# Causal attention: masks on the diagonal blocks only, score banks filled in pairs

## The diff under test

The mask matmul writes only the diagonal block of each head. Two jobs, one at either partition half, are filled together: both masks, then their products in turn. The waits are those of the later job of the pair. Projections and the quarters of the attention keep the order but stand behind pairs; the output matmuls come after job 7 in place of job 6.

```diff
@@ -127,7 +127,7 @@
 
         SCORE_JOBS = [(i, j) for j in (1, 2, 0) for i in range(4)]
         QK_AFTER = {1: 3, 3: 4, 5: 5, 7: 6, 9: 7}
-        V_AFTER = {0: (0,), 2: (1,), 4: (2, 3), 8: (4,), 10: (5, 6), 11: (7,)}
+        V_AFTER = {1: (0,), 3: (1,), 5: (2, 3), 9: (4,), 11: (5, 6, 7)}
 
         @block.sync
         def _(sp):
@@ -174,18 +174,24 @@
                                           start=True, stop=True)
                 mm.then_inc(s["v_done"], 1)
 
-            def score_bank(bank, mask, left, right, rows, i, j, left_late, right_late, par, done):
+            def score_banks(pair, mask, left, right, rows, j, left_late, right_late, par, done):
 
                 gs = range(4) if j == 0 else range(2 * j - 2, 2 * j)
                 width = 512 // len(gs)
-                nc.tensor.matmul(bank[:], ident_b[:], mask.unsqueeze(1).to_broadcast([128, len(gs), width]),
-                                 start=True, stop=False, skip_group_check=True)
-                at = slice(64 * (i % 2), 64 * (i % 2) + rows)
+                masked = slice(0, 128) if j == 0 or mask is mask_k else slice(128, 256)
+                diagonal = mask_k[:, 0:128] if mask is mask_k else mask_q[:, 128:256]
+                for job, i in pair:
+                    nc.tensor.matmul(banks[job % 4][:].rearrange("p (g t) -> p g t", t=width)[:, :, masked], ident_b[:],
+                                     diagonal.unsqueeze(1).to_broadcast([128, len(gs), 128]),
+                                     start=True, stop=False, skip_group_check=True)
                 for n, g in enumerate(gs):
-                    mm = nc.tensor.matmul(bank[:, width * n:width * n + width], left[at, par, 2 * g + i // 2, left_late],
-                                          right[at, par, 2 * g + i // 2, right_late], start=False, stop=n == len(gs) - 1,
-                                          skip_group_check=True)
-                mm.then_inc(s[done], 1)
+                    for job, i in pair:
+                        at = slice(64 * (i % 2), 64 * (i % 2) + rows)
+                        mm = nc.tensor.matmul(banks[job % 4][:, width * n:width * n + width], left[at, par, 2 * g + i // 2, left_late],
+                                              right[at, par, 2 * g + i // 2, right_late], start=False, stop=n == len(gs) - 1,
+                                              skip_group_check=True)
+                        if n == len(gs) - 1:
+                            mm.then_inc(s[done], 1)
 
             def scores(k, par, job):
 
@@ -197,13 +203,14 @@
                 if job == 4:
                     wait(pe, "split_ready", k, 8)
                 if job >= 4:
-                    wait(pe, "max_ready", k, jobs, job - 3)
+                    wait(pe, "max_ready", k, jobs, job - 2)
                 else:
-                    wait(pe, "pt_ready", k - 1, jobs, job + 9)
+                    wait(pe, "pt_ready", k - 1, jobs, job + 10)
+                pair = ((job, i), (job + 1, i + 1))
                 if j == 0:
-                    score_bank(banks[job % 4], mask_q[:, 128:256], qs, ks, A_ROWS, i, j, slice(0, 128), slice(0, 128), par, "s_done")
+                    score_banks(pair, mask_q, qs, ks, A_ROWS, j, slice(0, 128), slice(0, 128), par, "s_done")
                 else:
-                    score_bank(banks[job % 4], mask_q[:], qs, ks, A_ROWS, i, j, slice(128, 256), slice(0, 256), par, "s_done")
+                    score_banks(pair, mask_q, qs, ks, A_ROWS, j, slice(128, 256), slice(0, 256), par, "s_done")
 
             def scores_turned(p, was, job):
 
@@ -211,15 +218,16 @@
                     return
                 i, j = SCORE_JOBS[job]
                 if job < 4:
-                    wait(pe, "q_aug", p, 4, (2, 2, 3, 4)[job])
+                    wait(pe, "q_aug", p, 4, (2, 2, 3, 4)[job + 1])
                 if job < 4:
                     wait(pe, "max_ready", p, jobs)
                 else:
-                    wait(pe, "pt_ready", p, jobs, job - 3)
+                    wait(pe, "pt_ready", p, jobs, job - 2)
+                pair = ((job, i), (job + 1, i + 1))
                 if j == 0:
-                    score_bank(banks[job % 4], mask_k[:, 0:128], ks, qs, A_AUG, i, j, slice(128, 256), slice(128, 256), was, "st_done")
+                    score_banks(pair, mask_k, ks, qs, A_AUG, j, slice(128, 256), slice(128, 256), was, "st_done")
                 else:
-                    score_bank(banks[job % 4], mask_k[:], ks, qs, A_AUG, i, j, slice(0, 128), slice(0, 256), was, "st_done")
+                    score_banks(pair, mask_k, ks, qs, A_AUG, j, slice(0, 128), slice(0, 256), was, "st_done")
 
             def attend(t, par, quarter):
 
@@ -284,17 +292,18 @@
                 variance(u)
                 project(k, par, 2)
                 for job in range(jobs):
-                    scores_turned(p, was, job)
+                    if job % 2 == 0:
+                        scores_turned(p, was, job)
                     if job in QK_AFTER:
                         project(k, par, QK_AFTER[job])
                     for quarter in V_AFTER.get(job, ()):
                         attend(t, par, quarter)
                 values(k, par)
-                for job in range(jobs):
+                for job in range(0, jobs, 2):
                     scores(k, par, job)
                     if job == 6:
                         output(t)
-                    if job == 9:
+                    if job == 8:
                         mean(t)
 
             run(pe, slot)
```

## The computation

```python
q, k, v = (heads(q), heads(k), heads(v))
att = jnp.einsum('bhqd,bhkd->bhqk', q, k) * (1.0 / np.sqrt(hd))
causal = jnp.tril(jnp.ones((t, t), dtype=bool))
att = jnp.where(causal, att, -jnp.inf)
att = jax.nn.softmax(att, axis=-1)
y = jnp.einsum('bhqk,bhkd->bhqd', att, v)
y = y.transpose(0, 2, 1, 3).reshape(b, t, c)
return y @ W_proj + b_proj
```

## Baseline

| | |
|---|---|
| time, median of 3 runs | 4807.64 us (4807.0 to 4809.76) |
| span of the profiled execution (its three timed runs: 4809.76, 4807.64, 4807.0) | 4809.0 us |
| TensorE busy | 4210.8 us (88%) |
| VectorE busy | 3900.8 us (81%) |
| ScalarE busy | 3381.0 us (70%) |
| first matmul of the causal attention's projection to its last | 17.9 to 625.6 us |
| 350 to 550 us: TensorE, VectorE, ScalarE busy | 181.89, 143.61, 107.90 of 200 us |
| 350 to 550 us: granted TensorE clock | 0.91 |

### Profiler output for the unedited kernel

The page is one execution under the profiler, slowest core; times in us unless marked ns, Lnnn a source line. Parts: engine busy times, 40 slices in busy tenths (PEclk is TensorE's granted clock), DMA queues, the critical chain, the costliest instruction groups (busy, mean ns, idle before and its releaser), DMA issues. The chain is left out here.

```text
span 4809.0 us, 192113 instructions
## 1 busy us (share of the span) xinstructions
PE 4210.8 (88%) x74016; PEld 3351.0 (70%) x74017; DVE 3900.8 (81%) x6510; ACT 3381.0 (70%) x5947; POOL 2752.5 (57%) x3197
## 2 busy tenths in 40 slices
PE   7898875697454799999999999999999999999996
PEld 4444432375231688888887888888887888788884
DVE  5777757643446899999999999989999999999996
ACT  4555521254223688978997898879987898889994
POOL 3222213634221777767776777767776777677771
PEclk9999977798776999999999999999999999999997
DMA  3000003252210211121111211121112111121110
GB/s 150 1 0 0 0 0 118 88 200 77 95 59 19 67 44 48 41 63 46 47 48 51 57 43 48 42 65 42 48 43 59 47 48 44 40 67 45 48 43 30
DMA packets 141883, 255.16 MB, mean 53 GB/s; under 512 B 34160, under 2 KB 56944, under 8 KB 137072
## 3 DMA queue, kind: packets, MB, share of 16 engines
q1 hardware_dynamic: 133520, 235.49, 16.7%
q0 software_dynamic: 8192, 17.84, 1.3%
HBM read 70.76 MB, written 44.04 MB: 24 GB/s over the span
## 5 line engine op out<-in xcount | busy, mean ns | idle before, releaser
L2522 POOL TENSOR_TENSOR d_rc<-d_rc,d_rs 128x512 f32<-128x512 f32 x768 | 963.6, 1276 | 473.4 <-DVE d_rs L2605 459.1
L2532 POOL TENSOR_TENSOR d_rc<-d_rc,d_inv 128x1024 f32<-128x1024 f32 x384 | 722.9, 1903 | 121.2 <-DVE d_inv L2626 120.9
L2088 PE MATMUL d_pair<-d_W_high,d_xs_high 128*128 128x512 f32 x1152 | 519.0, 451 | 122.4 <-DVE d_W_low L2591 42.5
L2605 DVE TENSOR_TENSOR d_rc<-d_pair,d_rot 128x512 f32<-128x512 f32 x768 | 528.1, 688 | 89.1 <-ACT d_sq L2337 72.6
L2337 ACT ACTIVATE d_sq<-d_pair 128x512 f32<-128x512 f32 x768 | 435.2, 597 | 139.0 <-PE d_pair L2088 133.9
L2605 DVE TENSOR_TENSOR d_rs<-d_pair,d_rot 128x512 f32<-128x512 f32 x768 | 523.0, 681 | 0.0
L2088 PE MATMUL d_pair<-d_W_low,d_xs_high 128*128 128x512 f32 x1152 | 461.0, 400 | 1.5 <-issue 1.5
L2088 PE MATMUL d_pair<-d_W_high,d_xs_low 128*128 128x512 f32 x1152 | 461.5, 401 | 0.4 <-issue 0.4
L2615 DVE TENSOR_REDUCE d_ss<-d_sq 128x16 f32<-128x1024 f32 x384 | 448.3, 1210 | 0.0
L2235 PE MATMUL d_pair<-d_OT,d_Wo 128*128 128x128 f32 x3072 | 383.6, 279 | 0.0
L2132 PE MATMUL d_pair<-d_ident,d_rc 128*128 128x128 f32 x3072 | 368.2, 273 | 1.0 <-ACT d_sq L2337 1.0
(11 more groups left out here) (370 smaller groups left out, 11146.5 us busy)
## 6 DMA issues: line engine op xcount, KB each, us to landing
d_VW<-d_V SPq DMA_DIRECT2D x768, 128.0 KB, 2.4
d_VW<-d_V SPq DMA_DIRECT2D x576, 64.0 KB, 2.0
leaf_rows<-a_zeros SPq DMA_DIRECT2D x12, 1152.0 KB, 14.7
q_xrow<-leaf_rows SPq DMA_DIRECT2D x24, 576.0 KB
leaf_out<-q_yrow SPq DMA_DIRECT2D x24, 512.0 KB
d_W_whole<-Wqkv_dram SPq DMA_DIRECT2D x7, 1536.0 KB, 6.7
f_xrow<-leaf_rows SPq DMA_DIRECT2D x8, 576.0 KB, 3.7
b_table<-q_w_dram SPq DMA_DIRECT2D x4, 1024.0 KB, 8.6
```

What stands on the lines that cost most here:

```text
L2088: mm = nc.tensor.matmul(target, x_part[:, t.par, :], w_part[:, c, :], start=n == 0, stop=n == 2)
L2522: nc.gpsimd.tensor_tensor(own[:, :, a, :], own[:, :, a, :], other[:, :, 1 - a, :], ALU.add).then_inc(s[f"add{qk}_ready"], 1)
L2532: nc.gpsimd.tensor_tensor(heads(rc[:, t.par, half, :]), heads(rc[:, t.par, half, :]), inv[:, t.par, half, :].unsqueeze(2).to_broadcast([12 ...
L2605: ins = nc.vector.tensor_tensor(heads(target), heads(ps[:, j, :]), rot[:, t.par, half, cs, :].unsqueeze(1).to_broadcast([128, HP, DH]), AL ...
```

## Measured

Run time went up by 0.54%.

The changed kernel takes 4832.86 us against 4808.7 us of the kernel before on the same chip: ratio 1.0054, interval 1.0039 to 1.0068. It is slower by about 26 us where 40 us less were forecast.

The account below looks back on a forecast made before the run. TensorE, nearly without a gap in the causal attention, was taken as the bound; -1.9 us turned and -0.6 us net plain give -2.5 us a sequence, times 16 is -40 us: 4768 us, 8 in 10 between 4730 and 4798.

Parts of the forecast that it names:

- The sum: Causal attention, per sequence: -1.9 us turned half and -0.6 us net plain half, -2.5 us; times 16, -40 us.
- A pair of score banks takes about half the TensorE time: Causal attention: half mask columns save 0.32 us of a 1.28 us pair; another 0.32 us if partition-half matmuls overlap.
- In the turned scores about 2 us a sequence can be won before ScalarE limits: Turned half: ScalarE's exponentials wait for TensorE 1.30 and 1.09 us, so about 2 us can be won.
- The 2.21 us gap before the output stays, and the order costs 0.5 us: Plain half: TensorE's wait for VectorE's reciprocal stays; banks 6 and 7, ahead of the output, lose about 0.5 us.
- VectorE's later wait for a bank of 1.59 us is mostly given back: Plain half, after the output: faster banks mostly give back VectorE's 1.59 us wait for a bank.
- The strongest way to the other side: Attention: coarser waits keep the clock low beyond the output, each sequence loses 1 us, 4824 us; slower given 0.09.

## Looking back

### Why the prediction was wrong

The forecast was 4768 us, 40 us less; measured were 26 us more. The sum was 1.9 us less in the turned half of a sequence (keys on the partitions) and 0.6 us less in the plain half (queries on the partitions). Measured were 1.4 us more and 1.2 us more. "Filler" below stands for matmuls that compute nothing and were put into TensorE's gaps.

- *A pair of score banks takes about half the TensorE time.* Right, at the upper end of the forecast: 0.64 us for a pair where two banks took 1.28. Four matmuls of 256 columns in the two partition halves take 0.32 us, as two of them did one after the other. This fits the Trainium skill, "TensorEngine Tiling (Array Packing)", section "Key Properties", that different tiles of the array can run matmuls in parallel; the trace agrees. TensorE's busy time fell by 92 us. So it was not the saving on TensorE that was off, but what it brings.
- *In the turned scores about 2 us a sequence can be won before ScalarE limits.* This step failed. It took a TensorE that is busy without a gap for the one that sets the pace. With filler, at the full clock, the kernel before has turned halves of 25.2 and 23.7 us in turn, and the changed kernel 25.7 and 24.0. Without filler, where a half kept the full clock from end to end, TensorE was busy 22.9 of 25.2 us before and 19.4 of 25.8 us after: 3.5 us of work less and nothing won. It only waits longer, now up to 2.7 us before a projection, for VectorE's remainders (`rest`) of the projection before. ScalarE is busy 21.2 us of the 23.7 or 25.2, so in the shorter halves little more than 2 us were left to win at all.
- *The 2.21 us gap before the output stays, and the order costs 0.5 us.* Mis-sized. The pair of jobs 6 and 7 could no longer be filled ahead of VectorE's reciprocal, since it waits for the maximum behind it, and the gap became 4.47 us. With the clock kept by filler, the plain half of the changed kernel is still 1.0 us longer (14.7 against 13.8 us), where 0.6 us less were forecast.
- *VectorE's later wait for a bank of 1.59 us is mostly given back.* Wrong: it became 3.82 us, as the output ahead of that bank started later and ran at half the clock.
- *The strongest way to the other side: longer waits keep the granted clock low beyond the output, 4824 us.* This is the way that it went, with 9 in 100 given to a slower kernel, and further: 2.64 us a sequence in place of 1. The sum itself held no term for the clock. It was taken for a side matter though the kernel before showed a clock of 0.91 over its steady state and output matmuls of 2.51 us, which take 1.99 us at the full clock.

The main cause of the loss has two parts that work together. Less work and the coarser waits in TensorE's fixed order put longer gaps into it; and at these gaps its clock falls to 1.2 GHz, so that the work behind them takes up to twice as long (the output matmuls 3.78 us in place of 1.99). A sequence got longer by 2.64 us (40.96 to 43.60). With matmuls that compute nothing placed in the gaps of both kernels, so that the clock stays at 2.4 GHz, the difference is 1.46 us (38.17 to 39.63), the part of the waits; by this account the other 1.2 us is clock. By the times, 16 of the 26 us remain with the clock kept (the ratios 0.9971 and 0.9937 to the kernel before differ by 0.34%, that of the change without filler is 0.54%). Where the 1.46 us lie is read from the waits: two thirds are in the plain half, where VectorE waits about 1 us a sequence longer for filled banks.

The clock can cost time without any new wait. With only the masks made smaller, no pairs and the old waits, the kernel takes 4830.5 us against 4806.6, and a sequence 1.15 us more. There the earlier arrival of TensorE at a wait for VectorE makes a gap of 1.79 us out of one of 1.05. Turned halves of the longer kind take 26.6 to 28.2 us behind such a gap, against 25.2 us before at the full clock; those of the shorter kind take 26.5 us against 23.7. No filler was put into this kernel, so the clock as its cause rests on these halves, which do the same work. The Trainium skill, "TensorE: Matmul & The Clock Gate", section "What's actually happening", says that the throttled state is the default and activity releases it; the traces agree, with 0.5 behind the gap and 1.0 some microseconds of work later.

How far the two parts depend on each other is not settled, and the shares are rough. From one profiled run of each, the attention ended 30 us later by the change without filler (744.3 against 714.1 us) and 25 us later with filler in both (695.1 against 669.8 us); 7 of these 25 us arose before the steady state, against 3 of the 30, and why is open. Behind the attention, where the code is the same, the profiled runs differ by up to 21 us, so the split of the times is rougher than that of the sequences. Moving the output matmuls ahead of the pair again gave 17.0 us in the plain half against 17.1, at a lower clock (0.70 against 0.78), and that order was not tried with a filler; that the order, rather than another part of the pairs, makes the 1.0 us is therefore argued and not shown. Nor do the shares within the turned half's 0.45 us stand apart.

### What to carry to other kernels

Before TensorE work is taken away, look at what TensorE waits for next and at the granted clock by windows of 2 us: where it already waits for another engine, less work only widens the gap, and a gap that costs nothing by itself may cost a clock level for the 3 to 7 us behind it. A semaphore wait for the later of two jobs, in an engine with fixed order, holds up all that stands behind it. To put what is already ready ahead of it is the obvious answer, but it has to keep the clock as well: with the output matmuls put ahead of the waiting pair the kernel took 4834.9 us, no less than the changed kernel. Where a short gap can't be closed, matmuls into a free bank can pay: ten of them a sequence made the untouched kernel 32 us faster (4773.9 against 4806.3 us).

### What the runs showed of the hardware

- A kernel gets faster by useless matmuls: with ten of 512 columns in a gap of 2.2 us, the output matmuls behind them take 1.99 us in place of 2.5 to 3.0, and the plain half 13.8 us in place of 15.9.
- The clock can fall behind a gap of 1.79 us in work that is otherwise dense (small masks alone, clock 1.00 up to 258 us, 0.50 from 260 to 264 us), while in the kernel before it stayed at 1.00 behind a gap of 1.05 us in the same place. With small masks alone it fell in all eight turned halves that had a gap of 1.8 us there, and in none of the four with 1.07 to 1.27 us.
- With the same instructions in each slot the clock fell in some and not in others: turned halves of the shorter kind took 23.7 us at clock 1.00 and 26.5 us at 0.90 in one run, with VectorE busy 16.7 us in both.
- Matmuls of 48 rows in the two partition halves, into different banks, overlap fully: 0.32 us for four of 256 columns as for two.
